# Weight-magnitude pieces moved between stages of an attention and feed-forward kernel, with the maxima one block less ahead

## What was changed

Gate and up pieces in the attention stage no longer come two at one step but one at each of up to three steps of a unit: the first, the middle (`side_step`) and the last. Up has two such pieces in a unit (three from tile 14 on), gate three from tile 2 on, and the 48 that gate has more are down pieces, all on ScalarE. The gate/up stage sums five down pieces in a part on ScalarE instead of six, and the two in each part that GpSimd loaded for VectorE are gone. The maxima run two blocks beyond the next unit instead of three, and the shift rows come one step after the last maximum instead of two. For tile 1 the flip of the next keys moves one unit later. The first load of rounded down weights is issued ahead of the factor loads.

```diff
@@ -41,8 +41,10 @@
 
 
 ST0 = [sum(n_max(v) for v in range(u)) for u in range(NU + 1)]
-PRE_N = [0] + [2] * 13 + [3] * 2
-PRE0 = [sum(PRE_N[v // NP] for v in range(u)) for u in range(NU + 1)]
+UP_N = [0] + [2] * 13 + [3] * 2
+GD_N = [0, 2] + [3] * 14
+UP0 = [sum(UP_N[v // NP] for v in range(u)) for u in range(NU + 1)]
+GD0 = [sum(GD_N[v // NP] for v in range(u)) for u in range(NU + 1)]
 
 
 def side_step(u):
@@ -50,11 +52,17 @@
     return min(n_max(u) - 1, max(1, n_max(u) // 2))
 
 
-def pre_at(u, s):
-
-    side = (0, 2, 0, 1)[u % NP]
-    n = PRE_N[u // NP]
-    return (n - min(side, n) if s == 0 else 0) + (min(side, n) if s == side_step(u) else 0)
+def up_pieces(u, s):
+
+    at = (side_step(u), n_max(u) - 1, 0) if u % NP == 1 else (0, side_step(u), n_max(u) - 1)
+    at = sorted(at[:UP_N[u // NP]])
+    return [UP0[u] + k for k in range(UP_N[u // NP]) if at[k] == s]
+
+
+def gate_pieces(u, s):
+
+    at = (0, side_step(u), n_max(u) - 1)
+    return [GD0[u] + k for k in range(GD_N[u // NP]) if at[k] == s]
 
 
 BLK = [(u, s) for u in range(NU) for s in range(n_max(u))]
@@ -67,7 +75,7 @@
         return 2
     u, s = BLK[t]
     nx = n_max(u + 1) if u + 1 < NU else 0
-    return min(ST0[min(u + 3, NU)], ST0[u + 1] + -(-(s + 1) * nx // n_max(u)) + 3, NB)
+    return min(ST0[min(u + 3, NU)], ST0[u + 1] + -(-(s + 1) * nx // n_max(u)) + 2, NB)
 
 
 def weighted_count(t):
@@ -95,13 +103,13 @@
 
 
 def shift_of(t):
-    return [v for back in (1, 2) for v in last_maxima(t - back) if min(t - back + 2, ST0[v] - 1) == t]
+    return [v for back in (1, 2) for v in last_maxima(t - back) if min(t - back + 1, ST0[v] - 1) == t]
 
 
 def key_flip(u):
 
     i, p = u // NP, u % NP
-    return i + 1 < NT and p == (1 if i <= 1 else 2)
+    return i + 1 < NT and p == (1 if i == 0 else 2)
 
 
...
@@ -208,8 +216,8 @@
             for k in range(4):
                 at["w", st + 1, k] = len(at)
         if st < NA:
-            for k in range(6):
-                at["a", 6 * st + k] = len(at)
+            for k in range(5):
+                at["a", 5 * st + k] = len(at)
         for j in down_jobs(st):
             for k in range(2):
...
@@ -886,7 +892,7 @@
                     shift_parts(w)
             if s == 0 and p == 1 and i + 2 < NT:
                 x_stats(i + 2)
-            for k in range(PRE0[u] + sum(pre_at(u, b) for b in range(s)), PRE0[u] + sum(pre_at(u, b) for b in range(s + 1))):
+            for k in up_pieces(u, s):
                 absum(k)
             if s == side_step(u) and i + 1 < NT:
                 if p == 0:
@@ -979,10 +985,6 @@
         v.memset(rm, 0.0)
         v.wait_ge(d_sxb, 16)
 
-        def absum_down(k):
-            v.wait_ge(d_ab, 16 * (k + 1))
-            v.reduce_sum(wsums[:, 352 + k:353 + k], wpre, axis=AXX, apply_absolute_value=True).then_inc(v_ab)
-
         def hidden(n, k, b, src, order):
 
             v.wait_ge(s_sg, 4 * n + order)
@@ -1047,10 +1049,8 @@
             corner(st, 0, 0, B, 2, 1)
             for j in down_jobs(st - 1)[1:]:
                 down_share(j)
-            if st < NA:
-                absum_down(2 * st)
             if st == NA:
-                v.wait_ge(s_pc, PIECE["a", 95] + 1)
+                v.wait_ge(s_pc, PIECE["a", 79] + 1)
                 v.drain()
                 v.reduce_sum(wred[:, 2:3], wsums[:, 256:384], axis=AXX).then_inc(v_dred)
             if st + 1 < NS:
@@ -1060,8 +1060,6 @@
             corner(st, 2, 1, A, 5, 2)
             for j in down_jobs(st)[:1]:
                 down_share(j)
-            if st < NA:
-                absum_down(2 * st + 1)
             corner(st, 1, 1, C, 6, 3)
             if st == NA:
...
@@ -1208,7 +1206,8 @@
 
         def absum(k):
             s.wait_ge(d_pg, 16 * (k + 1))
-            s.activation(wpg, wpg, AF.Abs, accum_out=wsums[:, k:k + 1]).then_inc(s_abs)
+            col = k if k < 128 else 128 + k
+            s.activation(wpg, wpg, AF.Abs, accum_out=wsums[:, col:col + 1]).then_inc(s_abs)
 
         s.add_instruction(mybir.InstLoadActFuncSet(
             name=s.bass.get_next_instruction_name(), act_func_set_id=6, ins=[], outs=[]))
@@ -1227,7 +1226,7 @@
             weights(u, b)
             for w in last_weighted(st):
                 inverse_sum(w)
-            for k in range(PRE0[u] + sum(pre_at(u, c) for c in range(b)), PRE0[u] + sum(pre_at(u, c) for c in range(b + 1))):
+            for k in gate_pieces(u, b):
                 absum(k)
             if b == 0 and u + 3 < NU:
...
@@ -1312,15 +1311,15 @@
                 silu(n, 1, 3)
             if st < NA:
                 for k in range(3):
-                    absum_down(6 * st + k)
+                    absum_down(5 * st + k)
             for j in down_jobs(st)[:1]:
                 d_piece(j, 0)
             keep(st, 2, pair[3], 4)
             if st % 2:
                 silu(n, 3, 4)
             if st < NA:
-                for k in range(3, 6):
-                    absum_down(6 * st + k)
+                for k in range(3, 5):
+                    absum_down(5 * st + k)
             for j in down_jobs(st)[:1]:
                 d_piece(j, 1)
             for j in down_jobs(st)[1:]:
@@ -1417,13 +1416,17 @@
             i, p = u // NP, u % NP
             if p == 0 and i + 2 < NT:
                 x_load(i + 2)
-            for k in range(PRE0[u], PRE0[u + 1]):
-                if k:
-                    y.wait_ge(s_abs, k)
-                y.dma_start(wpg, pre_src(wg_d, k)).then_inc(d_pg, 16)
-                if k:
-                    y.wait_ge(v_abs, k)
-                y.dma_start(wpu, pre_src(wu_d, k)).then_inc(d_pu, 16)
+            for c in range(3):
+                k = GD0[u] + c
+                if k < GD0[u + 1]:
+                    if k:
+                        y.wait_ge(s_abs, k)
+                    y.dma_start(wpg, pre_src(wg_d, k) if k < 128 else pre_down(k - 128)).then_inc(d_pg, 16)
+                k = UP0[u] + c
+                if k < UP0[u + 1]:
+                    if k:
+                        y.wait_ge(v_abs, k)
+                    y.dma_start(wpu, pre_src(wu_d, k)).then_inc(d_pu, 16)
             if u >= 2:
                 a_store(u - 2)
...
@@ -1492,8 +1495,8 @@
                 for k in range(4):
                     stage_load(("w", st + 1, k), w_src(st + 1, k))
             if st < NA:
-                for k in range(6 * st, 6 * st + 6):
-                    stage_load(("a", k), pre_down(k))
+                for k in range(5 * st, 5 * st + 5):
+                    stage_load(("a", k), pre_down(48 + k))
             if st == NA:
...
@@ -1502,13 +1505,6 @@
             for j in down_jobs(st):
                 for k in range(2):
                     stage_load(("d", j, k), d_src(j, k))
-
-        y.wait_ge(v_fT, 1)
-        y.dma_start(f_d.ap().rearrange("o (p t) -> (o p) t", t=128), rowt[:]).then_inc(d_fT, 16)
-
-        def factor_load(g):
-            y.dma_start(fb[:, (g % 2) * 512:(g % 2) * 512 + 512],
-                        f_d.ap()[:, 512 * g:512 * g + 512].broadcast_to([128, 512])).then_inc(d_fb[g % 2], 16)
 
         def weight_load(n):
             r, k, half = n // 14, n % 14 // 2, n % 2
@@ -1521,11 +1517,20 @@
             off = ((r % 2) * 7 + DFORM[HSWEEPS[k]]) * 16384 + half * 8192
             y.dma_start(wdb[n % 3], wdq_d.ap()[:, off:off + 8192]).then_inc(d_wb[n % 3], 16)
 
+        y.wait_ge(d_wdq, 32 * NS)
+        y.wait_ge(t_p, 7 * NS)
+        weight_load(0)
+        y.wait_ge(v_fT, 1)
+        y.dma_start(f_d.ap().rearrange("o (p t) -> (o p) t", t=128), rowt[:]).then_inc(d_fT, 16)
+
+        def factor_load(g):
+            y.dma_start(fb[:, (g % 2) * 512:(g % 2) * 512 + 512],
+                        f_d.ap()[:, 512 * g:512 * g + 512].broadcast_to([128, 512])).then_inc(d_fb[g % 2], 16)
+
         y.wait_ge(d_fT, 16)
         factor_load(0)
         factor_load(1)
-        y.wait_ge(d_wdq, 32 * NS)
-        for n in range(112):
+        for n in range(1, 112):
             if n in (28, 56):
                 y.wait_ge(v_hs, vector_rounded(n // 28 * 32 - 1))
...
@@ -1606,13 +1611,6 @@
             g.wait_ge(v_rd, 3 * st + order)
             g.tensor_tensor(gt[k], gt[k], sxb[:, b * 1024:(b + 1) * 1024], ALU.mult).then_inc(p_gm)
 
-        def pre_load(k):
-            if k:
-                g.wait_ge(v_ab, k)
-            g.dma_start(wpre, pre_down(96 + k)).then_inc(d_ab, 16)
-
-        g.wait_ge(s_g0, 4)
-        pre_load(0)
         g.wait_ge(d_sxb, 16)
```

More of the change, by code:

```diff
@@ L276, in build_nc @@
     wtmp = at(202752, 2048, F16)
-    wpre = at(202752, 1024, F32)
     wdf = (at(63488, 4 * 512, F8), at(206848, 3 * 512, F8))
@@ L364, in build_nc @@
     d_pg, d_pu, s_abs, v_abs = S("d_pg"), S("d_pu"), S("s_abs"), S("v_abs")
-    d_ab, v_ab = S("d_ab"), S("v_ab")
     v_wred, d_wred, d_wrow, t_wsum, v_wscl = S("v_wred"), S("d_wred"), S("d_wrow"), S("t_wsum"), S("v_wscl")
@@ L1272, in absum_down @@
             s.wait_ge(d_st[r % 3], 16 * (r // 3 + 1))
```

(8 more changed lines are left out.)

## The computation

```python
def _quant_weight(w):
    scale = jnp.mean(jnp.abs(w)) + EPS
    wq = jnp.clip(jnp.round(w / scale), -1.0, 1.0)
    return (wq, scale)
...
gate = jax.nn.silu(_qlinear(x, w_gate))
up = _qlinear(x, w_up)
return _qlinear(gate * up, w_down)
...
xn = _layernorm(x, axis=-1)
x = x + _L0_attn_ref(xn, ...) + _L0_ffn_ref(xn, ...)
```

## The kernel as it stood

| what | value |
| --- | --- |
| time, median of 2 runs | 5124.11 us (5104.18 to 5144.03) |
| time of the profiled execution | 4877.63 us |
| span of the profile, slowest core | 4876.1 us |
| PE busy | 4034.6 us (83%) |
| DVE busy | 2853.3 us (59%) |
| ACT busy | 2242.7 us (46%) |
| chain that ended last, by engine | PE 41%, DMA 22%, DVE 11%, ACT 9% |
| chain, the loads of gate and up weights | up weight 7%, gate weight 5% |
| mean granted TensorE clock of the cores | 0.912 to 0.925 |

### One profiled run, no edit

How to read it: one execution, slowest core, us unless ns; L and a number is a source line. 1 busy time by engine, 2 the same in 40 slices (tenths; PEclk the granted TensorE clock), 3 DMA queues, 4 the chain that set the end, 5 groups by cost and what they waited for, 6 DMA issues and landing times.

```text
span 4876.1 us, 62309 instructions; the slowest of 8 cores (4823.0 to 4876.1 us)
## 1 busy us (share of the span) xinstructions
PE 4034.6 (83%) x20886; PEld 1635.7 (34%) x20886; DVE 2853.3 (59%) x3031; ACT 2242.7 (46%) x2428; POOL 1134.5 (23%) x958
## 2 busy tenths in 40 slices
PE   2677777778877876998888899999999959798989
PEld 1222222222222221443333344444444424343434
DVE  1455665666666664135555687888888863435251
ACT  1244444444545545006766777877787720000000
POOL 2222221111111110001111232332232322626340
PEclk7778898899989988999999999999999979998989
DMA  9144333322222245768888666766666676878876
GB/s 142 61 137 123 114 92 104 97 88 76 69 87 65 86 109 124 248 206 242 243 234 232 182 197 202 209 202 196 209 203 201 195 224 212 258 232 257 236 226 183
DMA packets 368041, 829.37 MB, mean 170 GB/s; under 512 B 58450, under 2 KB 218484, under 8 KB 347124
## 3 DMA queue, kind: packets, MB, share of 16 engines
q1 hardware_dynamic: 277972, 590.47, 41.3%
q0 software_dynamic: 71328, 201.35, 14.3%
q10 hardware_dynamic: 18432, 33.56, 2.5%
HBM read 699.43 MB, written 146.82 MB: 174 GB/s over the span
## 4 chain that ended last, share of the span: by engine, by line
PE 41%; DMA 22%; DVE 11%; ACT 9%; issue 7%; ACTq 4%; DVEq 4%; POOL 2%; POOLq 0%; SPq 0%
PE pair L739 11%; PE pair L648 11%; DMA arena<-wuT 7%; DMA arena<-wgT 5%; PE pair L475 4%; DMA arena<-wdT 3%; ACTq L1251 3%; PE pair L628 3%; DVE mx L817 3%; ACT arena L1250 2%; PE pair L542 2%; PE pair L528 2%; DMA arena<-h_s 2%; PE pair L546 2%; ACT arena L1252 2%
## 5 line engine op out<-in xcount | busy, mean ns | idle before, releaser
L648 PE MATMUL pair<-arena 128*128 128x512 f16 x7168 | 1593.3, 385 | 150.2 <-ACT arena L1294 148.2
L648 PEld LDWEIGHTS pair<-arena 128*128 128x128 f16 x7168 | 705.2, 99 | 1037.8 <-issue 232.1
L739 PE MATMUL pair<-arena 128*128 128x512 fp8e4 x3584 | 807.4, 389 | 120.6 <-ACT arena L1355 53.7
L1199 ACT ACTIVATE arena<-pair 128x1024 bf16<-128x1024 f32 x544 | 551.4, 1021 | 513.5 <-PE pair L532 512.8
L1250 ACT ACTIVATE arena<-arena,magv,wsinv 128x1024 f32<-128x1024 f32 x384 | 472.8, 1231 | 525.3 <-DMA arena<-wuT 182.5
L817 DVE TENSOR_REDUCE mx<-pair 128x2 f32<-128x1024 f32 x384 | 466.7, 1223 | 164.5 <-PE pair L500 159.8
L739 PEld LDWEIGHTS pair<-arena 128*128 128x128 f16 x3584 | 355.1, 100 | 572.7 <-issue 171.1
L1252 ACT ACTIVATE arena<-arena,nmagv 128x1024 f16<-128x1024 f32 x384 | 441.0, 1148 | 27.5 <-issue 1.4
L1009 DVE TENSOR_TENSOR arena<-pair,arena 128x1024 f32<-128x1024 f32 x192 | 234.5, 1221 | 331.4 <-PE pair L648 189.6
L528 PE MATMUL pair<-arena 64*128 64x512 bf16 x1088 | 233.1, 421 | 234.4 <-ACT arena L1188 136.5
L475 PE MATMUL pair<-arena 128*128 128x512 bf16 x1536 | 360.1, 389 | 53.5 <-DMA arena<-wq 26.0
(11 more groups left out here) (133 smaller groups left out, 4466.6 us busy)
## 6 DMA issues: line engine op xcount, KB each, us to landing
arena<-wgT SPq DMA_DIRECT2D x256, 512.0 KB, 4.3
arena<-wuT SPq DMA_DIRECT2D x256, 512.0 KB, 5.1
arena<-wdT SPq DMA_DIRECT2D x224, 512.0 KB, 5.6
arena<-wdq_s SPq DMA_DIRECT2D x112, 1024.0 KB, 7.2
h_s<-arena POOLq DMA_DIRECT2D x128, 512.0 KB, 6.6
arena<-h_s POOLq DMA_DIRECT2D x128, 512.0 KB, 7.7
arena<-x SPq DMA_DIRECT2D x32, 1024.0 KB, 6.7
y<-arena SPq DMA_DIRECT2D x16, 1024.0 KB, 9.6
```

The costliest lines, as they stand in the source:

```text
L648: ins = t.matmul(dst[:, e * 512:(e + 1) * 512], w[:, c * 128:(c + 1) * 128], x[:, c * 1024 + e * 512:c * 1024 + (e + 1) * 512], start=firs ...
L739: ins = t.matmul(dst[:, e * 512:(e + 1) * 512], h[:, cc * 256 + e * 128:cc * 256 + (e + 1) * 128], wdb[m % 3][:, c * 512:(c + 1) * 512], s ...
L1199: s.activation(pT[g % 4], both(("exp", u, k)), AF.Exp).then_inc(read(("exp", u, k)))
```

## Measured

The edit saved 4.6% of the run time.

| what | before | changed |
| --- | --- | --- |
| time, median | 5048.09 us (4881.09 to 5144.03, 10 runs) | 4668.56 us (4646.68 to 5015.48, 13 runs) |
| ratio, undisturbed runs | 1 | 0.9541, 95% interval 0.9515 to 0.9567 |
| attention stage (from 120 us to the first matmul of the output projection) | 1825.8 us | 1668.5 us |
| gate/up stage (first to last matmul) | 1720.7 us | 1670.9 us |
| from there to the first matmul of the down stage | 35.5 us | 37.7 us |

In some executions the cores of one die get a lower clock, and the ratios leave those out; the profiled execution of the changed kernel is one (granted clock 0.883 to 0.888 on cores 4 to 7, 0.945 to 0.949 on the others), so everything here is read from its cores 0 to 3. Stage times are medians over the cores, four for the changed kernel and eight for each other kernel. The kernel is 4.6% faster.

The account below looks back on a forecast made before the run. Attention was taken as engines in lockstep through three score buffers, stalled by load waits. 50 us net there, about 30 in gate/up and some 4 from the early load sum to 84 us (1.6%): 5040 us, range 4950 to 5130.

Parts of the forecast that it names:

- the mis-sized saving: Whole kernel: 84 us, 1.6%, from 50 us net in attention, about 30 in gate/up and some 4 from the early load.
- The exchange rate: Attention stage: waits falling from 622 to about 380 us, 240 us less, were claimed worth about 90 us of time.
- the stall that the forecast quoted: Attention stage: ScalarE idle 3.89 us before 1012.22, its load issued at 1008.40, placed at a unit's first step.
- a shorter wait stays at the first step: Attention, most units: 3.2 us of wait left on ScalarE and 3.5 us on VectorE at the first step.
- What was to be paid back: Attention: 48 more ScalarE pieces, 1.06 us each, and one block less between maxima and shift rows, about 40 us back.
- half of the 57 us lost there: Gate/up stage, first 16 parts: 469 us against 412 at the later rate; fewer pieces return about 30 us.
- The early weight load: First load of rounded down weights, issued ahead of the factor loads: claimed to save some 4 us.
- The way to be slower: First-step waits and extra ScalarE work delay exponentials: attention grows 100 us, gate/up returns 30, 5190 us; over 2% slower: 0.06.

## Looking back

### Why the prediction was wrong in size

**What was forecast and what came.** 5040 us, 1.6% faster, was forecast; the kernel took 4668.56 us, 4.6% faster than the kernel before in the same comparison. The direction and the two stages were right, and the time still lies outside the range of 4950 to 5130 us. Part of the 372 us is the base: the sum was taken off 5124 us, the median of two runs, while the profile that carried the terms was of 4877.63 us. At the measured ratio 5124 us would have become 4889 us, which is outside the range too, so that the base alone holds 220 us of the miss. The remaining 151 us are the mis-sized saving, 84 us against 235.

**The main cause** of the measured outcome is that the second of two pieces at one step no longer makes ScalarE and VectorE wait for a load into the single buffer, and so no longer holds back ScalarE's copy of a projection's bank, which TensorE waits for. The spread of the pieces alone took the attention stage from 1825.8 to 1644.8 us and the time to 0.9675 of the kernel before. Loads cut to 16 columns, with the pieces left where they were, took the stage to 1629.3 us: it is the wait for the load, not two sums in a row.

**The exchange rate was the step that failed.** The forecast put the fall of the waits at 240 us (622 to 380) and their worth at about 90 us of time. The waits did fall, from 632.6 to 384.6 us (medians over the cores), so their sum was right. But the worth is not in proportion to them. With the pieces spread and nothing else changed they fell to 256 us and the stage by 181 us, twice the 90; the 48 further pieces on ScalarE then brought them back to 367 us and the stage grew by 2 us. What counts is a wait that outlasts the 3.63 us projection beside it, because the copy of its bank comes behind the pieces on ScalarE and TensorE needs the bank. TensorE's own wait for that copy fell from 132.3 us in 34 waits to 33.9 us in 14 (core 1). Price such a wait by what TensorE stands for it, as TensorE's own row shows it, not by the rows of the engines that wait for the load.

**The clock was left out.** The forecast put nothing down for it. TensorE's busy time in the attention stage fell from 1369 to 1313 us for the same matmuls, as the granted clock rose from about 0.87 to 0.93. That is 56 of the stage's 157 us, on top of about 101 us less idle time. With the pieces spread and nothing else it was 48 of 181 us (1369 to 1321). The trace before would have told it: right after the stall that the forecast quoted the grant stood at 0.50 for 5 us.

**One row was placed wrongly.** The forecast called the stall at 1008.40 to 1012.22 us one of a unit's first step. It is the middle step of a `p = 1` unit, as the key projection and the layer norm's `Ln` beside it tell. Its 3.89 us of ScalarE's idle time cost TensorE only 1.48 us, and at this step the wait has gone in the changed kernel. The dear stalls lay elsewhere, at the first step of every fourth unit, where ScalarE waited for two pieces in a row before it copied the queries: there TensorE stood up to 9.6 us, and these 13 waits make 99.8 of the 132.3 us for the copy (core 1). In the changed kernel 32.5 us of them stay, behind one piece. That a shorter wait stays at the first step was forecast.

**What was to be paid back.** About 40 us were put down for the 48 pieces and the shorter lookahead. The pieces cost 2 us of the stage (1644.8 to 1646.7 us). The lookahead cost 14 and 22 us in the two pairs of kernels with spread pieces that differ in it alone, and 6 us in the pair without. So the stage's sum is 181 - 2 - 22 = 157 us, where 90 - 40 = 50 us was forecast. The whole time shows no difference with the lookahead put back (0.9538 against 0.9541), as 22 us lie within the interval.

**The gate/up stage** was put at 30 us and gave 50 (1720.7 to 1670.9 us), or 62 and 64 us between kernels that differ in the moved pieces and the early weight load. That less work and fewer loads in the first 16 parts give time back was right, and the share, half of the 57 us lost there, was too small. With the 32 pieces that GpSimd loads and VectorE sums left out alone, the stage took 34 us less and the kernel 0.9895 of its time; ScalarE's wait for its down pieces hardly moved (51.9 to 50.1 us), so by which way they cost stays open.

**The early weight load** was put at 4 us and gave nothing: the step from the gate/up stage to the down stage took 35.5 us before and 37.7 us after. In the changed kernel TensorE there waits for VectorE's rounding (19.33 us on core 3), no longer for the weights (17.87 us before).

**The way to be slower** had the waits of each unit holding up the exponentials. With the 48 further pieces ScalarE and VectorE did wait 111 us more, but the stage grew by 2 us only, and TensorE's wait for the copied bank did not grow (35.7 us before they came, 34.2 us with them, core 1). That the further waits end under the projection is argued from this, not shown one by one.

### What to carry to other kernels

Where one buffer is filled and read on the side, put its uses at least one load apart in each engine's order, and look at what stands behind the use in that order: here a side wait was paid where a bank copy queued behind it, and was nearly free where it ended under a long piece of TensorE work. If TensorE is starved in short gaps, count the clock as well as the gap. Check first that the time from which a sum is taken is that of the profile which gave its terms.

### What was not expected of the hardware

Removing gaps of a few microseconds made TensorE's unchanged attention work 4% shorter (1369 to 1313 us), at a mean grant of 0.93 instead of 0.87. And a load of 8 KB in 128 rows of 64 bytes took 1.7 us from issue to landing, where the 512 KB of a gate piece took 3.9 us before (medians in the attention stage, core 1), so cutting the bytes 64 times removed only 56% of the time. The Trainium skill, "DMA: Bandwidth & Descriptors", Anatomy of one DMA, puts a fixed cost of about 2.0 us on a transfer of GpSimd's queue; these loads are SyncE's, and the 1.7 us here is near it.
